# A recommendation tower on eight cores: the two first gram fills go ahead of the eighth fill of gathered rows, the x part ahead of the columns, and one VectorE sum behind the last gather

## The chip, the cores and the metric

The kernel runs on one Trainium2 chip, as the same program on 8 cores. Each core takes 256 of the 2048 items of the batch, and no core waits for another. The time is the device time of the slowest core in microseconds, here and in all that follows. In a core the engines are TensorE (PE, with its weight loads PEld), VectorE (DVE), ScalarE (ACT), GpSimd (POOL) and SyncE (SP), which only issues DMAs. Each engine works through its own instructions in their written order, and the engines meet at semaphores.

## The reference

For every item there is a vector of 128 dense features and one row from each of 26 embedding tables. The 27 vectors are multiplied with each other, every pair once, and a small network follows:

```
e = stack([tbl_f[ids[:, f]] for f in range(26)], axis=1)
combined = concatenate([dense[:, None, :], e], axis=1)           # 27 vectors of 128
inter = einsum('bfd,bgd->bfg', combined, combined)
z = concatenate([dense, inter[:, triu_i, triu_j]], axis=1)       # 128 + 351 numbers
h = concatenate([z, dense], axis=1)
h = maximum(h @ W_top1 + b_top1, 0)                              # 607 -> 512
h = maximum(h @ W_top2 + b_top2, 0)                              # 512 -> 256
y = h @ W_top3                                                   # 256 -> 1
```

The dense features enter the first layer twice, so the kernel adds their two blocks of weights (`w1x_two`) into one, `w1x_sum`, and multiplies once.

## The kernel before, in words

**Two ways to look rows up.** Eleven small tables ("hot") are looked up by multiplication: VectorE (and ScalarE for the last chunk) compares the ids with row numbers, which gives one-hot matrices, and TensorE multiplies the table with them. Each table is split into a rounded part (`high`, ScalarE) and the rest (`low`, VectorE, line 601), in six groups, and the order below calls the pieces `hot.<group>.<chunk>`. The other fifteen tables ("cold") are gathered: GpSimd issues 30 indirect DMAs one after the other (line 309), each of which brings 128 rows. They are used in nine fills of up to four gathers, `rows.0` to `rows.8`: fill 6 is gathers 23 to 26, fill 7 gathers 27 and 28, fill 8 gather 29 alone. TensorE transposes a fill into a `turn` bank (line 347) when its own semaphore `rows_landed[k]` is full, and ScalarE copies it into `feat` (line 556), which holds all 27 vectors of all 256 items.

**The gram.** `gram.k` is up to 32 items: TensorE makes the products of all pairs (line 370, 16 matmuls for 32 items; the trace counts 32, since each runs in two passes), in one of two PSUM banks by turns. ScalarE and VectorE each copy half of it into `gram` (line 487); this is called taking it. `gram.k` waits until `gram.(k-2)` is taken by both. The 256 items are two tiles of 128. Tile 0 is gram 0 to 3, which need only fills 0 to 3 of the gathered rows, and tile 1 is gram 4 to 8; gram 4, 5, 6, 7 and 8 need fills 4, 5, 6, 7 and 8. Gram 7 and 8 are half as large as the rest.

**The rest of a tile.** `cols.t` transposes the gram of tile t (line 386), for which the last even gram before it must be taken too, as the two use a bank in common. ScalarE and VectorE copy the result to `packed` (line 496). `pairs.t` transposes that (line 399), and it is copied to `pair` (line 503). `open1.t` begins the first layer with the dense features: x times `w1x_sum` (line 414). `layer1.t` adds the pairs (line 425), `layer2` and `layer3` end the tile (lines 442 to 453).

**What sets the order.** The string `ORDER` is written out by hand. TensorE, ScalarE and VectorE all go through it, and each does its own part of every step. The order within an engine is thus fixed; what an engine waits for holds up all that stands behind it on the same engine. GpSimd's queue holds nothing but the gathers after its start, and the DMAs of SyncE's queue (tables, x, weights) are issued by about 30 us.

Of the kernel before, what the change touches and what calls it, by code (L numbers as in the profile page):

```python
# [17 lines left out]
ALU = mybir.AluOpType  # L18
# [22 lines left out]
hot.1.5 hot.1.6 hot.1.7 rows.1 hot.2.0 hot.2.1 hot.2.2 hot.2.3 hot.2.4 hot.2.5 hot.2.6 hot.2.7 rows.2 hot.3.0  # L41
hot.3.1 hot.3.2 hot.3.3 hot.3.4 hot.3.5 hot.3.6 hot.3.7 rows.3 hot.4.0 hot.4.1 hot.4.2 hot.4.3 hot.4.4 hot.4.5
hot.4.6 hot.4.7 rows.4 hot.5.0 hot.5.1 hot.5.2 hot.5.3 hot.5.4 hot.5.5 hot.5.6 hot.5.7 hot.5.8 hot.5.9 rows.5
rows.6 rows.7 gram.0 gram.1 gram.2 gram.3 rows.8 gram.4 cols.0 open1.0 pairs.0 gram.5 gram.6 gram.7 layer1.0 gram.8
layer2.0.0 layer2.0.1 cols.1 layer3.0 pairs.1 open1.1 layer1.1 layer2.1.0 layer2.1.1 layer3.1
"""
WARM_UP = 2
# [44 lines left out]
def dlrm_tower(nc, shapes, xt, gather_rows, hot_ids, big_table, hot_tables, w1x, w1p, w2, small, out):  # L92
    feats, gcols, folds, krows = shapes.feats, shapes.gcols, shapes.folds, shapes.krows
    n1, n2, chunks, items = shapes.n1, shapes.n2, shapes.chunks, shapes.items
# [5 lines left out]
    GROUPS = len(HOT_GROUPS)  # L100
# [29 lines left out]
    fills = []  # L130
# [36 lines left out]
    with ExitStack() as ctx:  # L167
        def sb(name, shape, dt=F32):
            return ctx.enter_context(nc.sbuf_tensor(name, shape, dt))
# [4 lines left out]
        def sem(name):  # L174
            return ctx.enter_context(nc.semaphore(name))
# [16 lines left out]
        gram = sb("gram", [P, tiles, folds * GFOLD, QUADS])  # L192
# [5 lines left out]
        w1x_two = sb("w1x_two", [P, 2, hidden1])  # L198
        w1x_sum = sb("w1x_sum", [P, hidden1])
# [20 lines left out]
        weights_landed = [sem(f"weights_landed{n}") for n in range(4)]  # L220
        rows_landed = [sem(f"rows_landed{k}") for k in range(len(fills))]
# [6 lines left out]
        w1x_summed = sem("w1x_summed")  # L228
# [30 lines left out]
        SMALL, W1X, W1P, W2 = range(4)  # L259
# [11 lines left out]
        def onehot(d, c):  # L271
            return onehots[:, d % 2 * onehot_odd + c, 0:HOT_GROUPS[d] * items]
# [3 lines left out]
        @block.sync  # L276
        def _(sp):
            sp.dma_start(index[:], gather_rows).then_inc(index_landed, 16)
            first = HOT_GROUPS[0]
            for d, size in enumerate(HOT_GROUPS):  # L280

                group = slice(group_at[d], group_at[d] + size)
                if d < 2:
                    some = group if d == 0 else slice(first, HOT)
                    sp.dma_start(ids_all[:, some, :],
                                 hot_ids[:, some, :].to_broadcast([P, some.stop - some.start, items])) \
                        .then_inc(ids_landed[d], 16)
                if raw_after[d]:
                    sp.wait_ge(low_ready, raw_after[d])
                sp.dma_start(raw[:, raw_at[d]:raw_at[d] + size * chunks[d], :],  # L290
                             hot_tables[d].rearrange("p e c d -> p (e c) d")).then_inc(raw_landed[d], 16)
            sp.dma_start(x[:], xt).then_inc(x_landed, 16)

            parts = [(small_sb[:], small), (w1x_two[:], w1x), (w1p_sb[0:krows], w1p), (w2_sb[:], w2)]
            for n, (to, part) in enumerate(parts):
                sp.dma_start(to, part).then_inc(weights_landed[n], 16)
# [292 lines left out]
        @block.vector  # L589
        def _(dve):  # L590
            def make_onehot(d, c):

                nc.vector.tensor_scalar(onehot(d, c),  # L593
                                        ids_all[:, group_at[d]:group_at[d] + HOT_GROUPS[d], :]
                                        .rearrange("p e b -> p (e b)"),
                                        row_of[:, c:c + 1], None, ALU.is_equal).then_inc(onehot_dve, 1)

            def split_low(d):

                dve.wait_ge(high_ready, d + 1)  # L600
                nc.vector.tensor_tensor(parts_of(low_parts, d), raw_of(d), parts_of(high_parts, d).bitcast(F32),  # L601
                                        ALU.subtract).then_inc(low_ready, 1)

            nc.vector.memset(feat[:, :, feats:SLOT], 0.0).then_inc(feat_padded, 1)
            dve.wait_ge(index_landed, 16)
            nc.vector.tensor_tensor(row_index[:], index[:, 0, :], index[:, 1, :], ALU.add).then_inc(row_index_ready, 1)
            dve.wait_ge(row_int_made, 1)
            nc.vector.tensor_copy(row_of[:], row_int[:]).then_inc(row_of_ready, 1)

            nc.vector.memset(gram[:], 0.0).then_inc(gram_padded, 1)  # L610
            nc.vector.memset(one[:], 1.0)
            dve.wait_ge(row_of_ready, 1)
            nc.vector.tensor_scalar(row_minus[:], row_of[:], -1.0, None, ALU.mult).then_inc(row_minus_ready, 1)
            for what, a, b in steps:
                if what == "hot":
                    if b == 0:
                        if a < 2:
                            dve.wait_ge(ids_landed[a], 16)
                        else:
                            dve.wait_ge(onehot_used, a - 1)  # L620
                        for c in range(dve_chunks[a]):
                            make_onehot(a, c)
                        split_low(a)
                    if a == GROUPS - 1 and b == chunks[a] - 1:
                        dve.wait_ge(weights_landed[W1X], 16)
                        nc.vector.tensor_tensor(w1x_sum[:], w1x_two[:, 0, :], w1x_two[:, 1, :], ALU.add) \
                            .then_inc(w1x_summed, 1)
                elif what == "gram":
                    dve.wait_ge(gram_full, 2 * (a + 1))
                    take_gram(nc.vector.tensor_copy, a, (2, 3)).then_inc(gram_dve, 1)  # L630
                elif what == "cols":
                    dve.wait_ge(cols_full, COL_BANKS * a + 2)
                    take_cols(nc.vector.tensor_copy, 1).then_inc(cols_dve, 1)
                elif what == "pairs":
                    dve.wait_ge(pairs_full, 2 * a + 2)
                    take_pairs(nc.vector.tensor_copy, 1).then_inc(pairs_dve, 1)
                elif what == "layer1":
                    dve.wait_ge(weights_landed[SMALL], 16)
                    dve.wait_ge(wide_full, 2 * a + 2)
                    for n in range(2):  # L640
                        nc.vector.tensor_scalar(h1[:, 2 + n, :], wide[1][:, n * TILE:(n + 1) * TILE],
                                                b1[:, 2 + n:3 + n], 0.0, ALU.add, ALU.max).then_inc(h1_dve, 1)
                elif what == "layer2" and b == 1:
                    dve.wait_ge(l2_full, 2 * a + 2)
                    nc.vector.tensor_scalar(h2[:, 1, :], layer2_bank[1][:, 0:TILE], b2[:, 1:2], 0.0, ALU.add, ALU.max) \
                        .then_inc(h2_dve, 1)
# [80 lines left out]
```

## Time and profile before

| | us |
|---|---|
| median of three timed runs | 87.94 |
| lowest and highest of them | 87.67, 88.06 |
| the profiled execution's own time | 86.43 |
| span of its slowest core (core 5), first to last instruction | 84.6 |
| spans of the eight cores | 80.5 to 84.6 |
| busy on core 5: TensorE matmul, weight load | 58.6, 54.2 |
| busy on core 5: VectorE, ScalarE, GpSimd | 45.5, 45.7, 44.1 |

The span is shorter than the time of its execution by 1.8 us, which lies before the first and behind the last instruction. All rows below are from core 5, unless another core is named. A busy share is a mean over stages that are limited by different things: GpSimd is the busiest up to 54 us and idle from there on. TensorE's granted clock has two levels, 1.2 and 2.4 GHz, which the profile gives as 0.50 and 1.00.

### The profile page before, as it was taken

What the parts mean: (1) busy time and instruction counts of PE and PEld (TensorE: products, weight loads), DVE (VectorE), ACT (ScalarE), POOL (GpSimd) and SP (SyncE); (2) the same over time, 40 slices, a digit from 0 to 9 for tenths busy, and PEclk for the clock granted to TensorE, in tenths of its full rate; (3) what the DMA queues carried; (4) which work ended last, traced back from release to release, by engine and by line L of the source; (5) the groups of instructions that cost most, each with busy time, mean ns of one, the idle gap of its engine ahead of it and who ended that gap; (6) DMA issues with size and microseconds to landing.
All of it is one profiled execution on the core that took longest, in us unless ns stands there. A gap on an engine that the chain in (4) does not pass through costs nothing.

```text
span 84.6 us, 1504 instructions; the slowest of 8 cores (80.5 to 84.6 us)
## 1 busy us (share of the span) xinstructions
PE 58.6 (69%) x604; PEld 54.2 (64%) x604; DVE 45.5 (54%) x89; ACT 45.7 (54%) x80; POOL 44.1 (52%) x37
## 2 busy tenths in 40 slices
PE   2300089329999999890089952399858989999981
PEld 2100088129999899780089942189748979979970
DVE  4533689029999999999910000005983391631030
ACT  6000350199999999999224062425994393361211
POOL 3477887878888898998987787500000000000000
PEclk9999999985899999999957998555999999999999
DMA  0988998998795999999511222110000000000000
GB/s 13 43 147 288 383 330 275 302 296 310 248 310 147 296 278 222 258 233 218 144 46 35 62 62 58 35 39 4 0 8 0 0 8 0 0 0 0 8 0 0
DMA packets 2983, 10.81 MB, mean 128 GB/s; under 512 B 960, under 2 KB 1218, under 8 KB 2336
## 3 DMA queue, kind: packets, MB, share of 16 engines
q1 hardware_dynamic: 2012, 8.74, 35.9%
q0 software_dynamic: 960, 1.97, 9.4%
q8 instruction: 5, 0.08, 0.4%
q14 instruction: 2, 0.02, 0.1%
q10 hardware_dynamic: 4, 0.00, 0.0%
HBM read 10.70 MB, written 0.00 MB: 126 GB/s over the span
## 4 chain that ended last, share of the span: by engine, by line
POOL 47%; PE 26%; issue 10%; DMA 5%; ACT 3%; DVE 3%; POOLq 2%
POOL gathered L309 47%; PE work L370 8%; PE wide L425 7%; PE turn L442 4%; DMA gathered<-big_table,row_index 3%; DVE gram L487 2%; PE work L386 2%; DMA index<-gather_rows 2%; POOLq L167 2%; ACT gram L487 2%; PE wide L414 2%; PE work L399 1%; PE turn L451 1%; PE turn L347 1%; PE turn L453 1%
## 5 line engine op out<-in xcount | busy, mean ns | idle before, releaser
L309 POOL DMA_INDIRECT gathered<-big_table,row_index x30 | 43.3, 1444 | 9.5 <-issue 7.8
L593 DVE TENSOR_SCALAR onehot<-ids_all,row_of 128x512 fp32r<-128x512 int16 (+1 forms) x44 | 17.2, 463 | 2.7 <-DMA ids_all<-hot_ids 2.7
L511 ACT CAST high<-raw 128x2048 fp32r<-128x2048 f32 (+2 forms) x6 | 11.2, 1864 | 12.5 <-DMA raw<-hot_table 12.5
L487 DVE COPY gram<-work 32x208 f32<-32x208 f32 (+3 forms) x18 | 8.7, 481 | 16.6 <-PE work L370 16.3
L330 PE MATMUL work<-onehot,high 128*128 128x256 f32 x56 | 10.2, 344 | 10.6 <-ACT high L511 10.6
L330 PEld LDWEIGHTS work<-onehot,high 128*128 128x128 f32 x56 | 9.1, 246 | 11.4 <-ACT high L511 11.1
L601 DVE TENSOR_TENSOR low<-raw,high 128x2048 fp32r<-128x2048 f32 (+2 forms) x6 | 13.2, 2208 | 4.7 <-ACT high L511 4.7
L347 PE MATMUL turn<-ident,gathered 128*128 128x128 f32 x30 | 6.1, 328 | 9.5 <-DMA gathered<-big_table,row_index 9.5
L556 ACT COPY feat<-turn 128x512 f32<-128x512 f32 (+10 forms) x14 | 8.6, 687 | 6.4 <-PE turn L347 6.4
L347 PEld LDWEIGHTS turn<-ident,gathered 128*128 128x128 f32 x30 | 4.0, 165 | 10.6 <-issue 7.7
L487 ACT COPY gram<-work 32x208 f32<-32x208 f32 (+3 forms) x18 | 8.5, 472 | 4.2 <-PE work L370 4.1
L370 PE MATMUL work<-feat 128*58 128x52 f32 x256 | 9.7, 241 | 0.7 <-DVE gram L487 0.7
L370 PEld LDWEIGHTS work<-feat 128*58 128x58 f32 x256 | 9.0, 158 | 1.6 <-issue 0.8
L330 PE MATMUL work<-onehot,low 128*128 128x256 f32 x56 | 8.2, 304 | 0.0
L330 PEld LDWEIGHTS work<-onehot,low 128*128 128x128 f32 x56 | 7.8, 211 | 0.1
L330 PE MATMUL wide<-onehot,high 128*128 128x256 f32 x36 | 6.0, 324 | 0.3 <-ACT onehot L523 0.3
L425 PE MATMUL wide<-pair,w1p_sb 126*128 126x128 f32 x48 | 5.9, 279 | 0.0
L330 PEld LDWEIGHTS wide<-onehot,high 128*128 128x128 f32 x36 | 5.4, 228 | 0.6 <-ACT onehot L523 0.5
L425 PEld LDWEIGHTS wide<-pair,w1p_sb 126*128 126x128 f32 x48 | 5.5, 192 | 0.1
L330 PE MATMUL wide<-onehot,low 128*128 128x256 f32 x36 | 4.7, 286 | 0.0
L330 PEld LDWEIGHTS wide<-onehot,low 128*128 128x128 f32 x36 | 4.4, 192 | 0.1
L549 ACT COPY feat<-wide 128x512 f32<-128x512 f32 x2 | 2.1, 1033 | 4.1 <-PE wide L330 4.1
(42 smaller groups left out, 49.2 us busy)
## 6 DMA issues: line engine op xcount, KB each, us to landing
raw<-hot_table SPq DMA_DIRECT2D x4, 1024.0 KB, 14.8
raw<-hot_table SPq DMA_DIRECT2D x1, 1280.0 KB, 8.0
w1p_sb<-w1p SPq DMA_DIRECT2D x1, 756.0 KB
ids_all<-hot_ids SPq DMA_DIRECT2D x1, 640.0 KB, 9.4
raw<-hot_table SPq DMA_DIRECT2D x1, 512.0 KB, 8.2
w1x_two<-w1x SPq DMA_DIRECT2D x1, 512.0 KB, 11.8
w_sb<-w SPq DMA_DIRECT2D x1, 512.0 KB, 14.8
gathered<-big_table,row_index POOLq DMA_INDIRECT x30, 6.5
```

What stands on the lines that cost most here:

```text
L309: nc.gpsimd.indirect_dma_start(gathered[:, g, :], None, big_table, bass.IndirectOffsetOnAxis(ap=row_index[:, g:g + 1], axis=0)).then_inc(r ...
L330: ins = nc.tensor.matmul(bank[:, e % 2 * items:(e % 2 + 1) * items], parts_of(parts, d)[:, e * chunks[d] + c, :], onehot(d, c)[:, e * item ...
L347: ins = nc.tensor.transpose(turn[k % 2][:, n * P:(n + 1) * P], gathered[:, g, :], ident[:])
L370: ins = nc.tensor.matmul(pair_bank[k % 2][at:at + PROWS, 2 * q * gcols:2 * (q + 1) * gcols], two.rearrange("d j f -> d (j f)")[:, 1:1 + PR ...
L425: ins = nc.tensor.matmul(wide[n // 2][:, n % 2 * TILE:(n % 2 + 1) * TILE], w1p_sb[0:krows, gi, n * P:(n + 1) * P], pair[0:krows, gi, :], s ...
L442: ins = nc.tensor.matmul(layer2_bank[n][:, 0:TILE], w2_sb[:, c, n * P:(n + 1) * P], h1[:, c, :], start=(c == 0), stop=(c == n1 - 1))
L487: ins = copy(to.rearrange("p g q -> p q g"), src[:, :, j % 2, :])
L511: nc.scalar.copy(parts_of(high_parts, d), raw_of(d)).then_inc(high_ready, 1)
L549: nc.scalar.copy(feat[:, :, slot:slot + count].rearrange("d b e -> d e b"), hot_bank[banks_before[a] + k][:, 0:count * items] .rearrange(" ...
L556: ins = nc.scalar.copy(feat[:, starts[u]:starts[u] + size, slot:slot + count].rearrange("d b f -> d f b"), turn[a % 2][:, at:at + count * ...
L593: nc.vector.tensor_scalar(onehot(d, c), ids_all[:, group_at[d]:group_at[d] + HOT_GROUPS[d], :] .rearrange("p e b -> p (e b)"), row_of[:, c ...
L601: nc.vector.tensor_tensor(parts_of(low_parts, d), raw_of(d), parts_of(high_parts, d).bitcast(F32), ALU.subtract).then_inc(low_ready, 1)
```

## The change

Four things change, three of them in the order string:

- gram 0 and gram 1 stand ahead of `rows.7` instead of behind it;
- `open1.0` stands ahead of `cols.0` instead of behind it;
- gram 5 stands between `cols.0` and `pairs.0` instead of behind `pairs.0`;
- VectorE's sum `w1x_sum` stood behind its last `low` split (at the end of the `hot` steps) and waited for its weights. Now it stands at the step `rows.7`, that is behind the takes of gram 0 and 1 and ahead of that of gram 2, and waits for the last gather to have landed as well.

```
-rows.6 rows.7 gram.0 gram.1 gram.2 gram.3 rows.8 gram.4 cols.0 open1.0 pairs.0 gram.5 gram.6 gram.7 layer1.0 gram.8
+rows.6 gram.0 gram.1 rows.7 gram.2 gram.3 rows.8 gram.4 open1.0 cols.0 gram.5 pairs.0 gram.6 gram.7 layer1.0 gram.8
@@ VectorE
                         split_low(a)
-                    if a == GROUPS - 1 and b == chunks[a] - 1:
-                        dve.wait_ge(weights_landed[W1X], 16)
-                        nc.vector.tensor_tensor(w1x_sum[:], w1x_two[:, 0, :], w1x_two[:, 1, :], ALU.add) \
-                            .then_inc(w1x_summed, 1)
+                elif what == "rows" and a == len(fills) - 2:
+                    dve.wait_ge(rows_landed[-1], 16 * len(fills[-1]))
+                    dve.wait_ge(weights_landed[W1X], 16)
+                    nc.vector.tensor_tensor(w1x_sum[:], w1x_two[:, 0, :], w1x_two[:, 1, :], ALU.add) \
+                        .then_inc(w1x_summed, 1)
```

TensorE around the seventh and eighth fill, in the difference of the two programs (L347 is a fill's transposes, L370 a gram, L414 the x part, L386 the columns, L399 the pairs):

```order
 L347 MATMUL turn<-ident,gathered 128x128 [waits rows_landed6,rows_taken]
 L347 MATMUL turn<-ident,gathered 128x128 x3
+L370 MATMUL work<-feat 58x52 [waits x_placed,feat_padded,hot_taken,rows_taken]
+L370 MATMUL work<-feat 58x52 x31
 L347 MATMUL turn<-ident,gathered 128x128 [waits rows_landed7,rows_taken]
 L347 MATMUL turn<-ident,gathered 128x128
-L370 MATMUL work<-feat 58x52 [waits x_placed,feat_padded,hot_taken,rows_taken]
-L370 MATMUL work<-feat 58x52 x31
```

The 32 matmuls of gram 0 and 1 have moved from behind the wait for `rows_landed7` to ahead of it. Further on, behind gram 4, TensorE has:

```order
+L414 MATMUL wide<-x,w1x_sum 128x128 [waits hot_taken,x_landed,w1x_summed]
+L414 MATMUL wide<-x,w1x_sum 128x128 x3
 L386 MATMUL work<-ident,gram 96x122 [waits gram_padded,gram_dve,gram_act]
 L386 MATMUL work<-ident,gram 96x122 x8
-L414 MATMUL wide<-x,w1x_sum 128x128 [waits hot_taken,x_landed,w1x_summed]
-L414 MATMUL wide<-x,w1x_sum 128x128 x3
+L370 MATMUL work<-feat 58x52 [waits gram_dve,gram_act,rows_taken]
+L370 MATMUL work<-feat 58x52 x15
 L399 MATMUL work<-ident,packed 126x96 [waits cols_dve,cols_act]
 L399 MATMUL work<-ident,packed 126x96 x3
```

The x part has moved ahead of the wait of the columns, and the gram ahead of the wait of the pairs is gram 5. VectorE between its last `low` split and the take of gram 2 has:

```order
 L601 TENSOR_TENSOR low<-raw,high 128x2560 [waits high_ready]
-L626 TENSOR_TENSOR w1x_sum<-w1x_two 128x512 [waits weights_landed1]
 L487 COPY gram<-work 32x8x26 [waits gram_full]
 L487 COPY gram<-work 26x8x26
 L487 COPY gram<-work 32x8x26 [waits gram_full]
 L487 COPY gram<-work 26x8x26
+L628 TENSOR_TENSOR w1x_sum<-w1x_two 128x512 [waits weights_landed1,rows_landed8]
 L487 COPY gram<-work 32x8x26 [waits gram_full]
```

The sum has moved behind two takes and has one more semaphore to wait for. On ScalarE the copy of `rows.7` has moved behind the takes of gram 0 and 1, and that of `pairs.0` behind the take of gram 5, as the order string says.

## Rows read from the trace of the kernel before

**Rows 1.** Spans and mean granted TensorE clock, slowest core.

```profile
core 5: 84.6 us, clock 0.919
```

**Rows 2.** Chain of waits from 39 us: start us, length us, what.

```profile
52.27 2.58 DMA gathered<-big_table,row_index
```

**Rows 3.** Timeline of TensorE: start us, length us, line, work, count [idle before, releaser].

```profile
49.25 0.60 PE L347 MATMUL turn<-ident,gathered 128*128 128x128 f32 x4
52.43 1.09 PE L347 MATMUL turn<-ident,gathered 128*128 128x128 f32 x4 [2.58 <-DMA gathered<-big_table,row_index]
54.98 0.66 PE L347 MATMUL turn<-ident,gathered 128*128 128x128 f32 x2 [1.46 <-DMA gathered<-big_table,row_index]
55.57 4.44 PE L370 MATMUL work<-feat 128*58 128x52 f32 x96
...
61.55 1.06 PE L370 MATMUL work<-feat 128*58 128x52 f32 x32
63.81 1.11 PE L386 MATMUL work<-ident,gram 122*96 122x122 f32 x9 [1.20 <-ACT gram L487]
64.76 1.06 PE L414 MATMUL wide<-x,w1x_sum 128*128 128x128 f32 x8
65.66 0.49 PE L399 MATMUL work<-ident,packed 96*126 96x96 f32 x4
66.08 1.92 PE L370 MATMUL work<-feat 128*58 128x52 f32 x64
68.42 0.64 PE L370 MATMUL work<-feat 128*58 128x52 f32 x16 [0.42 <-DVE gram L487]
68.98 2.94 PE L425 MATMUL wide<-pair,w1p_sb 126*128 126x128 f32 x24
```

**Rows 4.** Timeline of GpSimd: four of the thirty gathers.

```profile
28.59 3.12 POOL L309 DMA_INDIRECT gathered<-big_table,row_index  x1 [0.27 <-issue]
...
39.73 3.76 POOL L309 DMA_INDIRECT gathered<-big_table,row_index  x1 [0.27 <-issue]
...
49.84 0.95 POOL L309 DMA_INDIRECT gathered<-big_table,row_index  x1 [0.27 <-issue]
...
53.48 0.94 POOL L309 DMA_INDIRECT gathered<-big_table,row_index  x1 [0.27 <-issue]
```

**Rows 5.** Timeline of VectorE, from its third last low split.

```profile
28.52 2.29 DVE L601 TENSOR_TENSOR low<-raw,high 128x2048 fp32r<-128x2048 f32 x1
...
39.26 2.82 DVE L601 TENSOR_TENSOR low<-raw,high 128x2560 fp32r<-128x2560 f32 x1
41.99 0.69 DVE L626 TENSOR_TENSOR w1x_sum<-w1x_two 128x512 f32<-128x512 f32 x1
57.49 1.06 DVE L487 COPY gram<-work 32x208 f32<-32x208 f32 x2 [14.81 <-PE work L370]
59.09 3.35 DVE L487 COPY gram<-work 32x208 f32<-32x208 f32 x6 [0.54 <-PE work L370]
```

**Rows 6.** Timelines of core 6: a gather, and VectorE's sum.

```profile
40.38 3.43 POOL L309 DMA_INDIRECT gathered<-big_table,row_index  x1 [0.31 <-issue]
...
42.31 0.69 DVE L626 TENSOR_TENSOR w1x_sum<-w1x_two 128x512 f32<-128x512 f32 x1
```

**Rows 7.** Windows: stretch, length, PE busy (count), granted clock, DMA share, GB/s.

```profile
51.50:52.00 0.50, 0.00 (x0) 1.00 0.37 107
52.50:53.00 0.50, 0.50 (x3) 0.50 0.44 123
59.50:60.00 0.50, 0.50 (x20) 1.00 0.00 0
```

**Rows 8.** Timeline of ScalarE: a fill's copies, and a take.

```profile
55.67 0.60 ACT L556 COPY feat<-turn 128x144 f32<-128x144 f32 x2 [1.10 <-PE turn L347]
...
62.44 0.38 ACT L556 COPY feat<-turn 128x128 f32<-128x128 f32 x1
62.68 1.01 ACT L487 COPY gram<-work 32x208 f32<-32x208 f32 x2
```

**Rows 9.** Line 309 by itself: from issue to landing, all gathers.

```profile
DMA to landing us min/median/max: 2.4/6.5/11.3
```

## The prediction, written before the changed kernel was run

> **What bounds the kernel now.** I read the spans first: core 5 is the slowest [rows 1], so all is worked out there. Then the chain of waits, followed back from the end. Its last 30 us are TensorE work with short stops for the takes of the grams. It comes to TensorE from a gather: GpSimd begins gather 28 at 52.27, and 2.58 us later it has landed [rows 2], which lets the transposes of fill 7 start at 54.98 [rows 3]. Ahead of that the chain is the row of gathers on GpSimd, one behind the other.
>
> In the timeline of TensorE the reader is to see three holes: 2.58 us ahead of fill 6, 1.46 us ahead of fill 7, and 1.20 us ahead of the columns, plus a small one of 0.42 us ahead of gram 7 [rows 3]. The grams behind fill 7 need nothing from it: gram 0 to 3 use fills 0 to 3.
>
> In the timeline of GpSimd a gather takes 0.94 us and the next follows 0.27 us later, but a few take over 3 us [rows 4]. Laid beside VectorE's timeline these are the ones that meet a `low` split. The gather of 39.73 ends at 43.49: the split runs from 39.26 to 42.08 and the sum of the x weights from 41.99 to 42.68 [rows 5], so it ends 0.81 us behind the sum. On core 6 it ends at 43.81, again 0.81 us behind the end of the sum, 43.00 [rows 6].
>
> The last view is the clock. It is full at 51.5, half from 52.5 on, after TensorE had stood still since 49.85, and full again by 59.5, at most 4.5 us after work resumed at 54.98 [rows 3, 7]. So grams 0 and 1 run at 1.2 GHz: gram 0 from 55.57 until its take starts at 57.49, 1.92 us, and gram 1 in the 1.60 us until 59.09 [rows 3, 5]; at 2.4 GHz one takes 1.06 us [rows 3].
>
> **Part 1, the sum leaves the gathers.** If the gather of 39.73 is held up until VectorE's last tensor_tensor ends, it now ends 0.81 us behind the split, at 42.08 + 0.81 = 42.89: 0.60 us earlier, the difference of the two ends 42.68 and 42.08. The gathers behind it run at a fixed pace, and fills 6, 7 and 8 need later ones, so all three land 0.60 us earlier. The ends of this price: zero, if the sum holds nothing up, and 0.69, its whole length. I take 0.60, since the same 0.81 us stands on both cores and a split alone does the same: the gather of 28.59 ends at 31.71, 0.90 us behind the split's end, 30.81 [rows 4, 5].
>
> The Trainium skill, page "SBUF — State Buffer", section "Who interferes with whom", says that a tensor_tensor on VectorE with both inputs in SBUF contends only with GpSimd's reads and, as an inference, does not stall the writing of DMA descriptors. The rows disagree: both long gathers above end a fixed time behind a tensor_tensor. By that rule this part would be worth nothing; it is the second rival.
>
> **Part 2, gram 0 and 1 in the hole ahead of fill 7.** Fill 6 now starts at 52.43 - 0.60 = 51.83. The clock is still full there [rows 7], so I give its four transposes the 0.6 us of fill 5's (0.60) instead of 1.09: done at 52.46. Then gram 0 without a wait (its fills and hot tables were taken by 51 us). It and gram 1 I keep at the slow price, 1.92 + 1.60: gram 1 is full at 55.98. Fill 7 has landed by 54.85 - 0.60 = 54.25, so its wait is gone. From here ScalarE sets the pace: it takes gram 1, copies fill 7 (0.60), takes gram 2 and 3, copies fill 8 (0.38), and takes gram 4 [rows 8]. Four takes at 1.01 to 1.06 are 4.1 us, with the copies 5.1. TensorE beside it needs as much: fill 7 at 0.3 to 0.66, grams 2, 3, 4 at 1.06 each, fill 8 about 0.3, and the last take 1.0. Both give 55.98 + 5.1 = 61.1, and the columns follow a take by 0.12 (62.68 + 1.01 = 63.69, then 63.81). They start at 61.2 instead of 63.81: **2.6 us**, of which 0.60 is part 1.
>
> This has grams 2 to 4 at 2.4 GHz. The clock rose at most 4.5 us after work resumed; resuming now at 51.83 and going on without a hole, it is up by 56.3, when gram 2 starts. If it stays low to the columns: 1.09 for fill 6, 1.92 + 1.60 for grams 0 and 1, 0.66, three grams at 1.60, 0.4 for fill 8, one take and 0.12 bring them to 63.5, only 0.3 us early. If it never falls: 52.46 + 2.12 = 54.58 for gram 1, and the same 5.2 us bring them to 59.8, 4.0 us early.
>
> **Part 3, the sum's new place.** It waits for gather 29. This starts at 53.48 - 0.60 = 52.88 and, at the 2.58 us of gather 28 [rows 2, 4], lands at 55.46, before VectorE has taken gram 1 (55.98 + 1.06 = 57.04). So the wait costs nothing, and 0.69 us of work goes from 57.04 to 57.73. Behind it in VectorE's row stands the take of gram 2, which is full at about 57.4: 0.3 us late. Gram 4 waits for that take (58.8), and TensorE would come to gram 4 at about 58.5; ScalarE's row is as late at that point. I put 0 to 0.3 us on it and take 0.1. The x part needs the sum only at 59.6 or later.
>
> **Part 4, behind gram 4.** TensorE stands 1.20 us ahead of the columns; the x part takes 0.90 of its row (64.76 to 65.66) and fits into that hole: cost nothing there, and 0.90 us go behind it [rows 3]. Gram 5 starts 0.95 us behind the columns' start, is full 1.14 us later (as 66.08 to the take), taken after 1.06, and gram 7 may start 0.14 later (68.42 stands so behind its take): 3.29 us behind the columns' start. TensorE gets there with 0.95 + 0.96 + 0.42 + 0.96 = 3.29, so the 0.42 us hole goes too. The pairs' take now stands behind gram 5's on both engines: 3.15 + 0.36 = 3.5 us, and the first layer asks for it at 3.29 + 0.56 = 3.85. Before, the first layer started 68.98 - 63.81 = 5.17 us behind the columns. **1.3 us** saved. If the pairs' take is what the layer waits for with some delay, 0.9 is left; that is the lower end. Behind it TensorE works without such holes and the order is as before, so what is saved reaches the end.
>
> **Sum.** 2.6 + 1.3 = 3.9, less 0.1 of part 3 and 0.2 for handovers whose margin is under a tenth (gram 4, gram 7): 3.6 us. The profiled execution took 86.43, so its like would take 82.8. The three timed runs lie higher, 87.67 to 88.06, and I take the same difference off their median: 87.94 - 3.6 = **84.3 us**.
>
> **The rivals.**
> 1. *The clock stays low until the columns.* For it: it had stayed low for over 4 us of work in the run shown. Against it: TensorE now works without a hole from 51.83 on. It leaves 0.3 + 1.3 = 1.6 us: 86.3.
> 2. *The sum does not hold up the gather.* The 0.60 us of part 1 are not there: 84.9. Against it: the two equal distances of 0.81 us.
> 3. *The clock does not fall at all*, as the hole ahead of fill 6 is shorter (49.85 to 51.83) and is followed by solid work. 4.0 + 1.3 = 5.3, less 0.3: 82.9.
> 4. *Slower: the sum's wait blocks VectorE's row.* It is one wait, for gather 29, and the takes of gram 2 and all later ones stand behind it. If it lands late, at L, then the sum (0.69), gram 2's take (1.06), gram 4 (1.06) and its take (1.02) and 0.12 follow: columns at L + 3.95. The change loses once that is over 63.81 + 1.3 = 65.1, that is L over 61.2, or 8.3 us after its issue. The longest landing in the trace is 11.3 [rows 9]; with it L = 64.2, the columns come at 68.1, 4.3 us late, and the end 3.0 us late: 90.9. Against it: such landings belong to the time of the table loads; by the windows around 52 us the DMA engines are busy for 0.37 to 0.44 and the landing took 2.58 us.
>
> **How the numbers follow.** Forecast 0.66, with its own range 83.6 to 85.0 from 0.9 instead of 1.3 in part 4, 0.3 in part 3, and the price of grams 0 and 1 (0.5 us less each at full clock). Rival 1: 0.10, rival 2: 0.08, rival 3: 0.10, rival 4: 0.04; 0.02 for no change that can be told. From the timed runs' spread about 0.5% can be told from nothing. The range takes in rivals 2 and 3 and most of the way to rival 1: 82.9 to 85.9. Faster by over 0.5%: 0.66 + 0.10 + 0.08 + 0.10 = 0.94. Within: 0.02. Slower: 0.04.
>
> **What would show it.** Part 1: the gather that meets the last `low` split ends 0.8 us behind the split and takes about 3.1 us instead of 3.76. Part 2: no TensorE idle time ahead of fill 7, gram 0 starting right behind fill 6, and the first take about 3 us earlier. The clock row: full again by 56.3. Part 3: the sum begins right behind the take of gram 1 and not later. Part 4: the x part lies inside the stop ahead of the columns, no idle time ahead of gram 7, and 3.9 to 4.3 us from the columns to the first layer. The prediction is wrong if the sum is seen to wait for its gather while a full gram stands in PSUM, or if the clock is low behind gram 2.

## The result, and the profile after

The changed kernel takes **84.85 us** (median of 10 executions, 83.2 to 94.98), the kernel before 87.85 (10 executions, 86.52 to 89.92). Between the medians lie 3.0 us, 3.4%. The ratio of 0.957, 95% interval 0.947 to 0.966, that is 4.3% faster, compares only the executions near each kernel's fastest, in which neither die was slower than the other. Forecast were 84.3, with 82.9 to 85.9. The profiled execution took 84.51 us with a span of 82.7 us.

All times in this section are from that one execution. The first view is the spans of its cores, span and mean granted TensorE clock, of the changed kernel; the four left out lie between 79.1 and 80.1 us. Core 5, the slowest in the profile of before [rows 1], is 3.0 us shorter:

```profile
core 0: 82.7 us, clock 0.917
core 1: 77.5 us, clock 0.934
...
core 4: 79.8 us, clock 0.979
core 5: 81.6 us, clock 0.937
```

Now the timeline of TensorE on core 4 of the changed kernel (start us, length us, line, work, count, idle time before it and its releaser):

```profile
51.72 0.63 PE L347 MATMUL turn<-ident,gathered 128*128 128x128 f32 x4 [1.59 <-ACT feat L556]
52.28 1.92 PE L370 MATMUL work<-feat 128*58 128x52 f32 x64
55.24 0.41 PE L347 MATMUL turn<-ident,gathered 128*128 128x128 f32 x2 [1.04 <-DMA gathered<-big_table,row_index]
55.58 1.92 PE L370 MATMUL work<-feat 128*58 128x52 f32 x64
57.42 0.33 PE L347 MATMUL turn<-ident,gathered 128*128 128x128 f32 x1
57.91 1.06 PE L370 MATMUL work<-feat 128*58 128x52 f32 x32 [0.16 <-DVE gram L487]
58.91 1.16 PE L414 MATMUL wide<-x,w1x_sum 128*128 128x128 f32 x8
60.17 1.12 PE L386 MATMUL work<-ident,gram 122*96 122x122 f32 x9
61.22 1.06 PE L370 MATMUL work<-feat 128*58 128x52 f32 x32
62.21 0.55 PE L399 MATMUL work<-ident,packed 96*126 96x96 f32 x4
62.69 1.51 PE L370 MATMUL work<-feat 128*58 128x52 f32 x48
```

These lines answer to those of [rows 3]. Gram 0 and 1 (the x64 of 52.28) run at full clock right behind fill 6, so fast that TensorE waits again for fill 7, 1.04 us. The x part has no stop ahead of it and the columns stand 0.1 us behind it. Gram 5 is one row, gram 6 and 7 are one row of 48 with no wait between them, where [rows 3] have 0.42 us. From the columns to the first layer it is 3.96 us on this core, and 3.94 to 3.98 on all eight, where it was 5.17.

And the same stretch on core 0, the slowest:

```profile
51.99 0.69 PE L347 MATMUL turn<-ident,gathered 128*128 128x128 f32 x4 [3.19 <-DMA gathered<-big_table,row_index]
52.62 2.04 PE L370 MATMUL work<-feat 128*58 128x52 f32 x35
54.99 0.34 PE L370 MATMUL work<-feat 128*58 128x52 f32 x2 [0.34 <-issue]
55.72 1.64 PE L370 MATMUL work<-feat 128*58 128x52 f32 x27 [0.38 <-issue]
57.30 0.69 PE L347 MATMUL turn<-ident,gathered 128*128 128x128 f32 x2
```

Gram 0 and 1 are torn in three, after 35 and after 37 of their 64 records, and what ended the idle time is "issue": no semaphore, no other engine. They reach from 52.62 to 57.36, 4.7 us instead of the 3.5 of the forecast. The four cores of die 0 all have idle time of this kind here or ahead of it, those of die 1 have none. Nothing of this was in the profile of before. It is what the experiments had to explain.

The clock of core 0 (stretch, length, PE busy, granted clock, DMA share, GB/s) fell between 52 and 53 us and is low for this whole time:

```profile
58.00:59.00 1.00, 1.00 (x22) 0.50 0.00 0
59.00:60.00 1.00, 1.00 (x39) 0.88 0.00 0
```

It is full again only from 59 on, 7 us after work resumed at 51.99. On cores 1, 2 and 4 it does not fall in this stretch at all.

VectorE and GpSimd of core 0 answer to [rows 4, 5]:

```profile
39.61 3.13 POOL L309 DMA_INDIRECT gathered<-big_table,row_index  x1 [0.30 <-issue]
...
39.10 2.82 DVE L601 TENSOR_TENSOR low<-raw,high 128x2560 fp32r<-128x2560 f32 x1
57.40 1.04 DVE L487 COPY gram<-work 32x208 f32<-32x208 f32 x2 [0.37 <-PE work L370]
58.47 0.69 DVE L628 TENSOR_TENSOR w1x_sum<-w1x_two 128x512 f32<-128x512 f32 x1
59.66 2.14 DVE L487 COPY gram<-work 32x208 f32<-32x208 f32 x4 [0.49 <-PE work L370]
```

The gather that meets the last `low` split ends at 42.74, 0.82 us behind the split's end of 41.92. The sum begins 0.03 us behind the take of gram 1, with no wait for its gather, and the take of gram 2 follows it after idle time: VectorE was free before gram 2 was full.

### The profile page after: what moved, and what is told of

Read it like the earlier page. It is cut to its first block, busy times and chain, and to the rows that moved or that the text cites. A ratio compares the mean times of both kernels' runs of the same rounds, so it can differ in the third digit from the quotient of the medians.

```text
span 82.7 us, 1505 instructions; the slowest of 8 cores (77.5 to 82.7 us)
## 1 busy us (share of the span) xinstructions
PE 59.4 (72%) x604; PEld 54.8 (66%) x604; DVE 45.4 (55%) x89; ACT 45.8 (55%) x80; POOL 43.1 (52%) x37
## 4 chain that ended last, share of the span: by engine, by line
POOL 43%; PE 29%; issue 12%; ACT 5%; DMA 5%; POOLq 4%; DVE 0%
POOL gathered L309 43%; PE work L370 10%; PE wide L425 7%; PE turn L442 4%; POOLq L167 4%; ACT gram L487 4%; DMA gathered<-big_table,row_index 3%; PE work L386 2%; DMA index<-gather_rows 2%; PE turn L347 2%; PE work L399 1%; PE wide L414 1%; PE turn L451 1%; PE turn L453 1%; ACT feat L556 0%
## 5 line engine op out<-in xcount | busy, mean ns | idle before, releaser
L309 POOL DMA_INDIRECT gathered<-big_table,row_index x30 | 42.3, 1409 | 10.2 <-issue 8.8
L330 PE MATMUL work<-onehot,high 128*128 128x256 f32 x56 | 10.2, 346 | 11.2 <-ACT high L511 11.2
L370 PE MATMUL work<-feat 128*58 128x52 f32 x256 | 10.8, 248 | 0.9 <-issue 0.7
L370 PEld LDWEIGHTS work<-feat 128*58 128x58 f32 x256 | 9.7, 163 | 2.3 <-issue 2.1
L347 PE MATMUL turn<-ident,gathered 128*128 128x128 f32 x30 | 5.3, 293 | 7.5 <-DMA gathered<-big_table,row_index 7.4
L347 PEld LDWEIGHTS turn<-ident,gathered 128*128 128x128 f32 x30 | 3.4, 144 | 8.5 <-issue 4.9
L330 PEld LDWEIGHTS wide<-onehot,high 128*128 128x128 f32 x36 | 5.9, 253 | 0.0
## 6 DMA issues: line engine op xcount, KB each, us to landing
w1x_two<-w1x SPq DMA_DIRECT2D x1, 512.0 KB, 10.4
```

The source lines that it names most:

```text
L309: nc.gpsimd.indirect_dma_start(gathered[:, g, :], None, big_table, bass.IndirectOffsetOnAxis(ap=row_index[:, g:g + 1], axis=0)).then_inc(r ...
L330: ins = nc.tensor.matmul(bank[:, e % 2 * items:(e % 2 + 1) * items], parts_of(parts, d)[:, e * chunks[d] + c, :], onehot(d, c)[:, e * item ...
L347: ins = nc.tensor.transpose(turn[k % 2][:, n * P:(n + 1) * P], gathered[:, g, :], ident[:])
L370: ins = nc.tensor.matmul(pair_bank[k % 2][at:at + PROWS, 2 * q * gcols:2 * (q + 1) * gcols], two.rearrange("d j f -> d (j f)")[:, 1:1 + PR ...
```

## The experiments

**Two measures.** The time of the slowest core scatters much more than the parts are worth: in the session of the next section the kernel before went from 84.0 to 99.1 us. For the totals I therefore also give the median of the eight spans of an execution, averaged over the executions, with a 95% interval from resampling the executions ("the middle core"). For the steps I use distances inside the profiles, core by core. The most useful is that from the start of the last gather to the start of the columns: it leaves out how early or late a core's gathers are. Over the 24 cores of three profiles of the kernel before its median is 10.4 us. The experiments come from three chips: e1 to e4 from one, e5 to e8 from a second, e9 to e12 from a third.

### The parts alone

The kernel before with one part of the change each:

```
e1  the sum at its new place, order string of before
e2  -rows.6 rows.7 gram.0 gram.1 ...      +rows.6 gram.0 gram.1 rows.7 ...
e3  -cols.0 open1.0 pairs.0 gram.5 ...    +open1.0 cols.0 gram.5 pairs.0 ...
```

Expected of the sum alone (e1):

> The kernel before with one thing changed: VectorE's sum of the x weights stands at its new place, behind the last gather (here ahead of the take of gram 0). Theory: the long gather that meets the last low split ends 0.8 us behind the split, about 3.1 us long on a core where it was 3.76, and fills 6 to 8 come 0.6 us earlier against the split's end; total 87.9 - 0.6 = 87.3. Rival (the sum holds no gather up): the gather still ends 1.4 to 1.5 us behind the split's end, total unchanged at 87.9. Second rival (the wait for the last gather costs): the take of gram 0 begins late behind the sum, total 88 or more.

Expected of the two grams alone (e2):

> The kernel before with gram 0 and 1 ahead of fill 7, all else in the old place. Theory: no TensorE idle time ahead of fill 7, the columns 2.0 us earlier against the arrival of fill 6, total 87.9 - 2.0 = 85.9. Rival (ScalarE or the clock gives it back): under 0.5 us, 87.5 or more.

Expected of the x part and gram 5 alone (e3):

> The kernel before with only the x part ahead of the columns and gram 5 ahead of the pairs. Theory: 3.95 us from the columns to the first layer instead of 5.17, with the columns starting no later behind the take of gram 4; total 87.9 - 1.2 = 86.7. Rival (the x part pushes the columns back): the columns start over 0.15 us behind the take of gram 4, and the total gains under 0.5 us.

| | median us, slowest core | middle core us | executions |
|---|---|---|---|
| before, same session | 86.89 | 82.52 (82.1 to 82.95) | 12 |
| e1, the sum | 87.66 | 81.79 (81.5 to 82.0) | 7 |
| e2, the grams | 85.94 | 81.88 (81.55 to 82.3) | 6 |
| e3, the x part and gram 5 | 86.81 | 81.67 (81.0 to 82.5) | 6 |

By the slowest core none of the three can be told from the kernel before: the intervals of the ratios are 0.999 to 1.065 for e1 and 0.988 to 1.037 for e2, and e3 has too few executions for one. By the middle core they gain 0.7, 0.6 and 0.85 us, 2.2 in sum, where 0.6, 2.0 and 1.2 were expected. Resampling gives 95% intervals of 0.2 to 1.3, 0.0 to 1.2 and -0.05 to 1.7 us for these differences, so the totals show the sum's gain, barely that of the grams, and not that of e3. The parts are shown by the distances inside the profiles.

Inside e1 the theory holds on all eight cores: the long gather ends 0.81 to 0.82 us behind the split's end, as on core 1, GpSimd and VectorE:

```profile
41.04 2.86 POOL L309 DMA_INDIRECT gathered<-big_table,row_index  x1 [0.27 <-issue]
...
40.26 2.82 DVE L601 TENSOR_TENSOR low<-raw,high 128x2560 fp32r<-128x2560 f32 x1
55.13 0.69 DVE L628 TENSOR_TENSOR w1x_sum<-w1x_two 128x512 f32<-128x512 f32 x1 [12.05 <-DMA gathered<-big_table,row_index]
56.60 1.05 DVE L487 COPY gram<-work 32x208 f32<-32x208 f32 x2 [0.78 <-PE work L370]
```

43.90 against 43.08. The sum is ready 0.78 us before gram 0 is full, so its wait costs nothing there, and so it is on six of the eight cores. On cores 2 and 4 the clock is full, gram 0 is done earlier, and the wait does cost; core 4:

```profile
52.14 0.69 DVE L628 TENSOR_TENSOR w1x_sum<-w1x_two 128x512 f32<-128x512 f32 x1 [7.50 <-DMA gathered<-big_table,row_index]
52.37 2.09 ACT L487 COPY gram<-work 32x208 f32<-32x208 f32 x4 [0.47 <-PE work L370]
52.86 2.13 DVE L487 COPY gram<-work 32x208 f32<-32x208 f32 x4
```

VectorE takes gram 0 right behind the sum, 0.5 us later than ScalarE does (0.4 on core 2). The second rival thus holds on two cores and falls on six.

Inside e3 the distance from the columns to the first layer is 3.95 to 3.97 us on all eight cores, 1.2 us less. The x part costs the columns at most 0.1 us: on core 2 it stands at 61.67, the columns at 62.96 without idle time in front, 0.10 us behind the end of the take of gram 4.

Inside e2 the eight cores fall into two kinds. On core 2, and the others of die 0, the columns stand 7.1 to 8.8 us behind the start of the last gather, 1.6 to 3.3 less than 10.4: the theory's 2.0, and more where the clock stayed up. On die 1 they stand 8.7 to 11.2 us behind (median 10.4), with torn rows or, on core 5, a late ScalarE; core 6:

```profile
52.08 1.06 PE L370 MATMUL work<-feat 128*58 128x52 f32 x32
53.59 0.31 PE L370 MATMUL work<-feat 128*58 128x52 f32 x3 [0.45 <-issue]
55.00 0.98 PE L370 MATMUL work<-feat 128*58 128x52 f32 x29 [1.11 <-issue]
```

and ScalarE has one too, behind the copy of fill 6 (core 6, the takes of gram 0 and 1; "remote" is idle time for which the profile names no instruction of the core as the releaser):

```profile
52.20 1.06 ACT L556 COPY feat<-turn 128x416 f32<-128x416 f32 x2 [0.26 <-PE turn L347]
55.35 2.15 ACT L487 COPY gram<-work 32x208 f32<-32x208 f32 x4 [2.09 <-remote]
```

So the grams' part is worth what was worked out on one die, and about nothing on the other, and the program waits for its slowest core.

### One more hole filled

The changed kernel with gram 0 ahead of fill 6 as well:

```
-rows.5 rows.6 gram.0 gram.1 rows.7 ...
+rows.5 gram.0 rows.6 gram.1 rows.7 ...
```

> The changed kernel with gram 0 ahead of fill 6 as well. Theory: TensorE's hole of 2 to 3 us ahead of fill 6 is of the same kind as the one ahead of fill 7 and can be filled with gram 0, which needs only the hot tables; gram 0 runs before the clock falls (1.06 us), so the columns come 1.2 to 1.9 us earlier, total 84.85 - 1.5 = 83.3. Rival (ScalarE's row of takes and copies sets the pace from here on, the hole is off the path): under 0.4 us, 84.5 or more.

It did not gain: 85.83 us (8 executions), middle core 79.86 (79.3 to 80.6), where the changed kernel had 79.57 (79.4 to 79.8) over the 13 executions of its own session. It was not run beside e4, so the two can be compared only roughly. On a core without stops gram 0 runs in the hole as was expected, as on core 3:

```profile
48.16 1.06 PE L370 MATMUL work<-feat 128*58 128x52 f32 x32
52.55 1.08 PE L347 MATMUL turn<-ident,gathered 128*128 128x128 f32 x4 [3.33 <-DMA gathered<-big_table,row_index]
53.57 1.85 PE L370 MATMUL work<-feat 128*58 128x52 f32 x32
```

and the columns stand 7.25 us behind the start of the last gather. On the four cores of die 0 it is 7.3 to 9.1 us, median 7.6, so against 8.05 on such cores of the changed kernel (below) the hole gives about 0.4 us and not the 1.2 to 1.9 of the expectation. In the median over its executions the faster die's middle core is at 78.45 us and the slower die's at 81.85, where the changed kernel has 79.2 and 80.4 in its session: 0.75 us less and 1.45 more. That the stops grow as the work is packed closer is not shown: on die 1 the distance is 9.9 to 11.4 us, median 10.5, and in e2, on the same chip and less packed, it was 10.4. The rival of the expectation had the right total; its reason, that the hole is off the path, may hold for most of it.

### The changed kernel again, the order alone, the sum one step earlier

> The changed kernel once more, as it is, beside the others on one chip. Theory: TensorE and ScalarE stops of 0.3 to 3 us without a releaser, seen in four of eight cores of its first profile around 49 to 55 us, come at random over cores and executions, whatever the kernel; here again some 2 to 5 cores of 8 show them, and these cores alone reach the columns more than 9.5 us behind the start of the last gather (7.4 to 8.8 without). Rival (one disturbed execution): none here.

> The kernel before once more. Theory (the stops are there as well, and lie in TensorE's holes ahead of fills 6 and 7): 1 to 4 of 8 cores show a late copy of the last hot bank on ScalarE, or a stop of TensorE, between 46 and 56 us. Rival (the new order brings them): none in eight cores, as in the profile shown ahead of the prediction and in the run with the sum alone.

> The changed kernel with the sum back behind the last low split, so all of the new order and not the sum's new place. Theory (the parts add up): against the changed kernel beside it, all cores' spans 0.6 us longer in the median, and the long gather ends 0.8 us behind the sum, 1.4 to 1.5 behind the split. Rival (with the hole ahead of fill 7 gone, the sum's place is worth nothing or more than its 0.6 us): a difference of 0 or of 1.5 us.

> The changed kernel with the sum one step earlier in VectorE's row: still waiting for the last gather, but ahead of the takes of gram 0 and 1 instead of behind them. Theory: the wait now binds; gram 0 is full before gather 29 has landed, VectorE begins the sum about 2.7 us behind the start of the last gather and its take of gram 0 another 0.7 us later, up to 2 us late on cores with a full clock, and gram 2 on TensorE stands for it; the columns come 0.5 to 1.5 us later against the last gather. Rival (ScalarE's row sets the pace anyway): no difference in the columns.

e7 is the kernel before with the new order string, e8 is the changed kernel with

```
-                elif what == "rows" and a == len(fills) - 2:
+                elif what == "rows" and a == len(fills) - 3:
```

| | median us, slowest core | middle core us | executions |
|---|---|---|---|
| before, same session | 87.05 | 82.67 (82.4 to 82.95) | 23 |
| e5, the changed kernel | 84.33 | 79.22 (78.9 to 79.6) | 7 |
| e7, new order, sum in the old place | 86.08 | 80.28 (79.7 to 80.8) | 13 |
| e8, sum ahead of gram 0's take | 86.48 | 80.75 (80.3 to 81.2) | 11 |

By the ratio that gave the result above, e5 is at 0.980 of the kernel before (0.965 to 0.996), e7 at 0.995 (0.984 to 1.005) and e8 at 0.997 (0.985 to 1.009). So on this chip the slowest core shows the whole change as about 2% and not 4.3%, and e7 and e8 can't be told from the kernel before by it.

**What the sum's place is worth with the new order.** The whole is worth 3.45 us at the middle core and the order alone 2.4; the sum's place then is worth 1.06 (0.4 to 1.7), which may be the 0.6 that it moves the gathers by, or more. In the median over executions the faster die is alike in e7 and e5 (78.9 and 79.0 us), the slower one is not (81.7 and 79.4). Die by die, die 0, which has the stops, is 2.3 us longer in e7 (1.7 to 3.0), die 1 0.3 (-0.6 to 1.1). So with the new order the sum's new place pays on the die with the stops. Why, these runs do not tell.

**e8: the sum's wait can cost.** On core 5, a core without stops, VectorE, TensorE and the last gather read:

```profile
55.67 0.69 DVE L628 TENSOR_TENSOR w1x_sum<-w1x_two 128x512 f32<-128x512 f32 x1 [13.69 <-DMA gathered<-big_table,row_index]
56.39 4.47 DVE L487 COPY gram<-work 32x208 f32<-32x208 f32 x8
...
57.56 2.20 PE L370 MATMUL work<-feat 128*58 128x52 f32 x64 [0.81 <-DVE gram L487]
...
52.77 0.94 POOL L309 DMA_INDIRECT gathered<-big_table,row_index  x1 [0.27 <-issue]
```

The sum starts when gather 29 has landed, 2.90 us behind its start, and only then is gram 0 taken, with gram 1, 2 and 3 behind it in one row; TensorE stands 0.81 us for it ahead of gram 2. On the four cores without stops the columns stand 9.0 to 10.4 us behind the start of the last gather, 8.05 in the median of the twelve such cores of the changed kernel. In the median, 9.3, this is 1.3 us later. The theory's 0.5 to 1.5 us are there, and with them the mechanism of the prediction's fourth rival; one step later in the row it costs nothing.

**e5 and e6: where the stops are.** The changed kernel has them again on the four cores of die 0 and on no other. On core 3 it is the largest of the set, ScalarE's copy of the last hot bank, which gram 0 waits for:

```profile
57.38 1.01 ACT L549 COPY feat<-wide 128x512 f32<-128x512 f32 x1 [10.60 <-remote]
```

TensorE had finished that bank at 50.79, so the copy comes 6.6 us late; this core's span is 87.3 us where the others have 76.7 to 82.3. The expectation's 9.5 us fell: cores 0 to 2, with their stops, reach the columns after 8.7 to 9.1. So did its "at random over cores", as all are on one die. The kernel before has one core of eight with a late copy, core 1, also on die 0:

```profile
51.40 1.01 ACT L549 COPY feat<-wide 128x512 f32<-128x512 f32 x1 [6.54 <-remote]
```

1.8 us late, and the copy behind it is late by 1.2 more, so that TensorE has to wait for it ahead of fill 7; this core is at 12.97 us from the last gather to the columns. TensorE has no stop of its own. Two more kernels with the fills and grams in the old order show late copies, of 0.4 to 0.7 us: e3 on cores 6 and 7, e10 (below) on core 7. The rival for e6 ("the new order brings them") falls for ScalarE. For TensorE between the grams it is left standing; further ahead, in the hot lookups, e10 has stops of TensorE too.

### Are they tied to the gathers?

The changed kernel without its last seven gathers:

```
-            for k, fill in enumerate(fills):
+            for k, fill in enumerate(fills[:6]):
```

> The changed kernel without the last seven gathers (23 to 29); fills 6 to 8 transpose the rows of earlier gathers a second time, so this part of the output is left wrong. Theory (the stops of one die's TensorE and ScalarE between 48 and 58 us come from the traffic of the late gathers): no stop without a releaser in any core, spans of the two dies alike, all cores 2 to 3 us shorter. Rival (they come from the supply of instructions when TensorE runs on without holes): the four cores of one die stop as before, somewhere in grams 0 to 3.

The middle core is at 76.2 us (75.7 to 76.55, 4 executions; 83.2 for the kernel before beside it), and there is no stop in any of the eight cores. Core 1:

```profile
46.62 1.92 PE L370 MATMUL work<-feat 128*58 128x52 f32 x64 [0.31 <-issue]
```

Gram 0 and 1 are one piece of 1.92 us on all eight. The 0.31 us ahead of them is the same on seven cores: it is the end of ScalarE's copy of the hot bank (45.47 and 1.0 us), for which gram 0 waits. TensorE runs here with fewer holes than in any other kernel of the set, so the rival, that running on without holes is enough for a stop, falls as far as one profile can show it. All six profiles of kernels with both the new order and the late gathers have stops on one die (the first profile, e4, e5, e7, e8, and e12 below). The edit takes away two things at once, the traffic of the late gathers and GpSimd's work on them, and the runs do not part them.

**The die goes with the chip.** Wherever a profile of an experiment has stops at the last fills and the first grams, they are on die 1 on the chip of e1 to e4 (e2, e3, e4), on die 0 on that of e5 to e8 (all four), on die 1 on that of e9 to e12 (e10, e11, e12), with the old order as with the new. The spans of all executions agree (median of a die's four cores): die 1 is the longer one in all eight of e4, by 1.4 to 8.7 us, die 0 in all thirteen of e7, by 0.2 to 5.4. The kernel before beside them has no such side (die 0 is the longer one in 8 of 12 and in 13 of 23).

What is not gone are single late cores: the slowest core of these four executions is at 81.6 us in the median, over 5 us above the middle one, and no profile of this kernel caught such a one.

### The sum made longer

```
+                        for n in range(2):
+                            nc.vector.tensor_tensor(spare[:, n, :], w1x_two[:, 0, :], w1x_two[:, 1, :], ALU.add)
                         nc.vector.tensor_tensor(w1x_sum[:], w1x_two[:, 0, :], w1x_two[:, 1, :], ALU.add) \
```

> The kernel before with two more tensor_tensor of the same size (into a spare tile) ahead of the sum, in the old place: three in a row behind the last low split. Theory (each two-input operation of VectorE holds up the gather that meets it): the long gather ends 0.8 us behind the third, about 2.0 to 2.1 us behind the split's end, and fills 6 to 8 come 1.3 us later. Rival (only the split holds it up, and the 0.8 us are a chance of the sum's length): it ends 1.4 us behind the split's end, as before.

On core 0, VectorE and GpSimd:

```profile
40.52 2.81 DVE L602 TENSOR_TENSOR low<-raw,high 128x2560 fp32r<-128x2560 f32 x1
43.26 1.28 DVE L628 TENSOR_TENSOR spare<-w1x_two 128x512 f32<-128x512 f32 x2
44.46 0.68 DVE L629 TENSOR_TENSOR w1x_sum<-w1x_two 128x512 f32<-128x512 f32 x1
...
41.33 4.63 POOL L310 DMA_INDIRECT gathered<-big_table,row_index  x1 [0.30 <-issue]
```

The gather ends at 45.96, 0.82 us behind the third sum's end (45.14) and 2.63 behind the split's (43.33). The expectation's "2.0 to 2.1" was added up wrongly: three sums of 0.6 us and 0.8 make 2.6. The mechanism is as expected: each two-input operation that follows the split without a gap holds the gather for its whole length. The one timed execution of this kernel, 98.8 us, says nothing of the sum, as core 5 was held up for over ten microseconds ahead of it. TensorE, ScalarE:

```profile
42.99 0.37 PE L331 MATMUL work<-onehot,low 128*128 128x256 f32 x1 [1.82 <-issue]
44.44 0.37 PE L331 MATMUL work<-onehot,low 128*128 128x256 f32 x1 [1.07 <-issue]
46.71 1.09 ACT L550 COPY feat<-work 128x512 f32<-128x512 f32 x1 [17.89 <-remote]
```

TensorE does single matmuls of the hot lookups with stops between them that no semaphore ended, in a kernel with the old order. In three of the seven executions of the kernel before beside it the span of core 5 is 93 to 97 us too, so such a hold-up is not the new order's.

### A third profile of each

> The kernel before, for a third profile. Theory (the holes ahead of fills 6 and 7 cover the stops): stops of over 0.2 us without a releaser on TensorE or ScalarE between 46 and 58 us in 0 to 2 of 8 cores, all of one die, and no core more than 11 us from the start of the last gather to the columns unless it has one.

> The changed kernel, for a third profile. Theory: TensorE stops without a releaser of 0.2 us or more in grams 0 and 1 on all four cores of one die and on none of the other, whose cores take 7.4 to 8.8 us from the start of the last gather to the columns. Rival (chance over cores): stops on both dies or on none.

The changed kernel has no stop on die 0 this time. On die 1 cores 4, 6 and 7 have theirs in grams 0 and 1, and core 5 was held up in its hot lookups as in e10 (span 95.6; ScalarE stands for 16.1 us until 43.55), so it can't be read there. Core 6:

```profile
50.20 1.16 PE L370 MATMUL work<-feat 128*58 128x52 f32 x35
51.77 0.26 PE L370 MATMUL work<-feat 128*58 128x52 f32 x2 [0.41 <-issue]
53.17 0.95 PE L370 MATMUL work<-feat 128*58 128x52 f32 x27 [1.15 <-issue]
```

They are in the same instructions as on core 0 of the first profile: after 35 records, and after 37. Over the three profiles of the changed kernel, the twelve cores of the dies without stops take 7.4 to 8.75 us from the start of the last gather to the columns (median 8.05). The eleven readable ones of the other dies take 8.5 to 13.8 (median 9.1). So a stopped core loses 1.1 us in the median and up to 5.7.

The kernel before shows a late ScalarE copy on core 5 (5.9 us) and no stop on TensorE. Core 6 stands at 11.3 without a stop, so "no core over 11 without one" fell: its fill 7 landed late.

## Why the prediction was right, and where it was not

The time came out within the range, 0.55 us above the forecast. Step by step:

- **Part 1, right.** The gather that runs into the last `low` split ends 0.80 to 0.83 us behind VectorE's last two-input operation on every core where the two meet: behind the sum in the kernels that have it in the old place, behind the split in the others, and behind the third sum in e10. There is one exception, core 0 of e3, where it ended 0.82 us behind the split although the sum followed. The sum is 0.60 us on top of the split. The other splits say the same: in the three profiles of each kernel and in e1, 327 gathers begin more than 0.05 us into a split; 296 of them end 0.8 to 0.9 us behind its end, and 24 end 1.4 us behind, where the sum follows. A gather that is under way when the split begins is not held by it. The second rival is refuted for these gathers, and with it the inference in the Trainium skill, page "SBUF — State Buffer", section "Who interferes with whom", that such an operation does not stall the writing of descriptors.
- **Part 2, the step that failed.** Worked out were 8.3 us from the start of the last gather to the columns (52.88 to 61.21). On cores without stops it measured 8.05, a little better, since the clock often stayed up; on core 5, for which it was worked out, 8.75, at the low clock. But gram 0 and 1 had been given 3.5 us with nothing in between, and on one die of each profile TensorE or ScalarE stood still beside them for 0.3 to 6.6 us. The profile of before could not show it on TensorE, since it stood there for the fills anyway, and none of its eight cores had a late ScalarE copy. The term was mis-sized by 1.1 us in the median of those cores.
- **The clock, a bound too tight.** "At most 4.5 us after work resumed" was read from one core, and counted from 54.98, though TensorE had resumed work with fill 6 at 52.43 [rows 3] and the rows show the clock full again only at 59.5 [rows 7], 7 us later. On core 0 of the changed kernel it took 7 us too; on core 5 the clock was half until 57.0, not 56.3, and grams 0 and 1 took 3.4 us. On cores 1, 2 and 4 the clock never fell. The third rival was thus there on three cores. The first was there only in part: on core 0, the longest, the clock was full again about 4 us before the columns.
- **Part 3, right.** The sum begins behind the take of gram 1 with no wait. e8 shows that one step earlier the wait costs 1.3 us on the cores without stops, and on two cores of e1 the wait costs 0.4 and 0.5 us.
- **Part 4, right.** 3.95 us measured from the columns to the first layer, 3.85 forecast; 1.2 us saved against 1.3. The stop ahead of gram 7 is gone, and the x part lies in the former stop.

Put together for a core without stops: 0.6 + (10.4 - 8.05) + 1.2 = 4.15 us; for one with them 0.6 + 1.3 + 1.2 = 3.1. The forecast had 3.6 for the slowest core, the measured difference is 3.0. That this lies so near to 3.1 may be chance: the one is a difference of medians of slowest cores, the other is put together from medians of cores in other executions. The range held because it was wide enough for a loss that the forecast had not seen, and that is luck. That the slowest core is one of the stopped ones holds for the first two profiles of the changed kernel, where it is core 0 and core 3.

**Shown and open.** Shown: the stops at the first grams fall on the cores of one die in a profile, and on the same die in all profiles of a chip; where they tear gram 0 and 1 they do so between records 26 and 46 of 64; and in the one profile without the last seven gathers there is none. Not shown is their cause. That TensorE and ScalarE wait there for their own instructions fits the missing releaser, but it was only argued, and the trace gives it no support. It lists the DMA packets of the instruction queues: in the changed kernel one of 16 KB lies beside grams 0 and 1, on core 0 of the first profile from 53.18 to 54.50, before both of its stops (54.66 and 55.34), on core 4, without stops, from 52.90 to 53.88. Over the three profiles it takes 0.9 to 1.4 us on cores with stops and on cores without, and as long in e9. Why it is one die, and why the sum's old place makes them worse, stays open.

## What to carry to other kernels

An engine's idle time ahead of a transfer is worth filling with work that doesn't need it, and the sum can be read off the timeline; but what was hidden under that idle time comes out with it, so look at it on all cores and in more than one profile before the whole hole is counted as gain. Where descriptors are written by GpSimd, keep two-input VectorE operations out of the time of the gathers that the end depends on: in these traces each was paid in full, down to 0.6 us. Operations with one input are not free either: of 338 gathers in the six profiles of the two kernels that ran beside the one-hot comparisons alone, 214 took over 1.1 us instead of 0.94 (median 1.28). A short two-input operation may be put behind the last gather by a wait, if it stands at a place in its engine's row where that wait is already over, on the cores with the full clock as well.

## What was not expected of the hardware

- TensorE and ScalarE stood still for 0.3 to 6.6 us with no releaser in the profile, at 49 to 58 us, around the last gathers: in each profile that has the new order and all gathers, in some of the old order, and on the same die in all profiles of a chip. Single cores were held up for over ten microseconds earlier, in their hot lookups.
- The time of a kernel's slowest core went from 84.0 to 99.1 us in 12 executions of the same program in one session, while the middle core of each stayed between 81.2 and 83.9: single cores are held up, not all.
- The clock rose 7 us after TensorE resumed work on one core, and didn't fall on three others in the same execution.
